# Two full-head attention stages: scores of the next four heads ahead of the older weighted products, and a turn's two left-over copies ahead of the next exponentials

### What does this kernel compute?

```python
def _L0_xattn_ref(q, latent_kv, Wq, Wkv_expand, Wout):
    ...
    scores = jnp.einsum('bhqd,bhkd->bhqk', qh, kh) * inv_sqrt_d
    causal = jnp.tril(jnp.ones((sq, sk), dtype=bool))
    scores = jnp.where(causal, scores, jnp.finfo(scores.dtype).min)
    attn = jax.nn.softmax(scores, axis=-1)
    out = jnp.einsum('bhqk,bhkd->bhqd', attn, vh)
    out = out.transpose(0, 2, 1, 3).reshape(b, sq, H)
    return out @ Wout.T
```

### What was edited?

TensorE's loop now goes by turns. After the scores of turn Q come the transposes of the last two units of turn Q-1, the weighted products of turn Q-1, and then the transposes of the first two units of turn Q. Before, the products of turn Q-1 came after the transposes of units 4Q and 4Q+1. ScalarE's loop takes both copies of the last two units of turn Q-1 ahead of all exponentials of turn Q; before, one exponential stood ahead of each copy. After them it runs exponentials 4Q and 4Q+1, copy 4Q, exponential 4Q+2, copy 4Q+1 (in the second stage), exponential 4Q+3. VectorE's order, the work itself, the tiles and the waits inside each function stay.

```diff
-            for s in range(UNITS + T_LAG):
-                if s < UNITS and s % QUAD == 0:
-                    scores(s // QUAD)
-                if s >= T_LAG:
-                    transposes(s - T_LAG)
-                if s >= OUT_LAG and (s - OUT_LAG) % QUAD == 0:
-                    weighted((s - OUT_LAG) // QUAD)
+            for Q in range(QUADS + 1):
+                if Q < QUADS:
+                    scores(Q)
+                if Q:
+                    transposes(Q * QUAD - 2)
+                    transposes(Q * QUAD - 1)
+                if 0 < Q < QUADS:
+                    weighted(Q - 1)
+                if Q < QUADS:
+                    transposes(Q * QUAD)
+                    transposes(Q * QUAD + 1)
...
-            for s in range(UNITS + T_LAG):
-                if s < UNITS:
-                    exps(s)
-                if s >= T_LAG and (s - T_LAG) % QUAD != ON_DVE:
-                    copies(s - T_LAG)
+            for Q in range(QUADS + 1):
+                if Q:
+                    copies(Q * QUAD - 2)
+                    copies(Q * QUAD - 1)
+                if Q < QUADS:
+                    exps(Q * QUAD)
+                    exps(Q * QUAD + 1)
+                    copies(Q * QUAD)
+                    exps(Q * QUAD + 2)
+                    if ON_DVE is None:
+                        copies(Q * QUAD + 1)
+                    exps(Q * QUAD + 3)
```

More of the change, by code:

```diff
@@ L182, in attention_stage @@
     NET = 2 * QUAD
-    T_LAG, OUT_LAG = 2, 7
     ON_DVE = 1 if drop else None
```

### What did one profiled run look like?

The page is one execution under the profiler, slowest core; times in us unless marked ns, Lnnn a source line. Parts: engine busy times, 40 slices in busy tenths (PEclk is TensorE's granted clock), DMA queues, the critical chain, the costliest instruction groups (busy, mean ns, idle before and its releaser), DMA issues. The chain is left out here.

```text
span 2762.0 us, 33873 instructions
## 1 busy us (share of the span) xinstructions
PE 2459.6 (89%) x11932; PEld 1770.6 (64%) x11932; DVE 1776.4 (64%) x3142; ACT 1217.8 (44%) x1632; POOL 1115.3 (40%) x795
## 2 busy tenths in 40 slices
PE   6689999999878699995799999999999999987646
PEld 3458878887763455553477777777777777753314
DVE  2465666667521444443698888888888888731677
ACT  3222222222110122221377777777777777751522
POOL 0111011111100355542287777776776777770003
PEclk9799999999869799997899999999999999988868
DMA  1110000000000999995300000000000000005000
GB/s 58 37 60 31 31 16 31 31 31 20 27 0 24 267 295 292 305 287 149 111 18 27 22 27 27 28 27 27 28 27 27 27 27 27 10 10 190 1 8 16
DMA packets 87686, 186.93 MB, mean 68 GB/s; under 512 B 12964, under 2 KB 32548, under 8 KB 87025
## 3 DMA queue, kind: packets, MB, share of 16 engines
q1 hardware_dynamic: 72864, 158.47, 17.6%
q0 software_dynamic: 14672, 26.50, 4.8%
HBM read 171.82 MB, written 21.50 MB: 70 GB/s over the span
## 5 line engine op out<-in xcount | busy, mean ns | idle before, releaser
L2573 POOL TENSOR_TENSOR lh_acc<-lh_acc,lh_e 128x512 f32<-128x512 f32 x240 | 363.9, 1516 | 281.8 <-ACT lh_e L2460 271.9
L2667 DVE TENSOR_TENSOR lh_lo<-lh_e,lh_hi 128x1024 fp32r<-128x1024 f32 x256 | 446.4, 1744 | 40.1 <-ACT lh_e L2460 39.9
L2576 POOL TENSOR_TENSOR lh_acc<-lh_acc,lh_e 128x512 f32<-128x512 f32 x240 | 375.9, 1566 | 18.8
L2648 DVE TENSOR_REDUCE lh_nmx<-psum 128x1 f32<-128x512 f32 x512 | 333.7, 679 | 75.0 <-PE psum L2270 74.8
L2457 ACT ACTIVATE lh_hi<-psum 128x1024 fp32r<-128x1024 f32 x256 | 262.6, 1026 | 255.8 <-PE psum L2288 255.7
L2451 ACT COPY psum<-lh_mrow 128x1024 f32<-128x1024 f32 x256 | 262.0, 1024 | 5.9
L2460 ACT ACTIVATE lh_e<-psum 128x1024 f32<-128x1024 f32 x256 | 261.1, 1020 | 3.7 <-POOL lh_acc L2576 3.7
L2299 PE MATMUL psum<-lh_hi,la_kv_hl 128*128 128x512 f32 x512 | 243.7, 476 | 0.5 <-ACT lh_cxT L2466 0.5
L2286 PE MATMUL psum<-lh_qh,la_kvT_hi 128*128 128x512 f32 x512 | 202.4, 395 | 0.0
L2300 PE MATMUL psum<-lh_hi,la_kv_hl 128*128 128x512 f32 x512 | 202.4, 395 | 0.0
L2287 PE MATMUL psum<-lh_qh,la_kvT_lo 128*128 128x512 f32 x512 | 200.8, 392 | 0.0
(11 more groups left out here) (371 smaller groups left out, 4916.3 us busy)
## 6 DMA issues: line engine op xcount, KB each, us to landing
moew_gu<-in_L_ffn_gate_up SPq DMA_DIRECT2D x64, 768.0 KB, 8.3
moew_wd<-in_L_ffn_w_down SPq DMA_DIRECT2D x64, 384.0 KB, 25.2
dn_w<-in_L_attn_W_heads SPq DMA_DIRECT2D x16, 1024.0 KB, 5.2
lh_r<-in_L_xattn_Wq SPq DMA_DIRECT2D x16, 512.0 KB, 3.7
lh_r<-in_L_xattn_Wo SPq DMA_DIRECT2D x16, 512.0 KB, 3.7
lh_r<-in_L_xattn_w_kc_q SPq DMA_DIRECT2D x16, 384.0 KB, 3.1
in_raw_all<-in_ctx SPq DMA_DIRECT2D x16, 256.0 KB, 4.5
ffnw_up<-in_L_ffn_up SPq DMA_DIRECT2D x1, 4096.0 KB, 21.6
```

What stands on the lines that cost most here:

```text
L2573: nc.gpsimd.tensor_tensor(a, a, e[n % 2][:, 0, :], ALU.add).then_inc(S["summing"], 1)
L2576: nc.gpsimd.tensor_tensor(a, a, e[n % 2][:, 1, :], ALU.add).then_inc(S["summed"], 1)
L2648: V.tensor_reduce(nmx[:, t, c:c + 1], src[:, :], AX.X, ALU.max, negate=True).then_inc(S["max_done"], 1)
L2667: V.tensor_tensor(lo[n % 2][:, :, :], e[n % 2][:, :, :], hi[n % 2][:, :, :].bitcast(F32), ALU.subtract).then_inc(S["lo_ready"], 1)
```

### What were the times without the change?

| | |
|---|---|
| time, median of 3 runs | 2770.9 us (2765.91 to 2775.24) |
| profiled execution | 2763.73 us, its span 2762.0 us |
| PE, DVE, ACT busy over the span | 2459.6, 1776.4, 1217.8 us |
| first stage: L449 first and last start | 45.9 and 93.5 us |
| second stage: L449 first and last start | 2550.5 and 2618.2 us |
| second stage, 2550 to 2627 us: a copy L413, a reciprocal L458 | 569 ns, 1757 ns |
| first stage: granted clock by stretches of 7 us from 52 us | 0.76, 1.00, 0.76, 1.00, 0.76, 0.76 |
| second stage: granted clock from 2569, 2579, 2588, 2597, 2607, 2617 us | 0.83, 0.81, 1.00, 0.83, 0.83, 0.83 |

### Did it help?

Run time went down by 1.0%.

The changed kernel takes 2744.52 us (median of 4 runs, 2741.55 to 2747.86), the kernel before 2771.71 us (median of 4, 2765.91 to 2775.24). The ratio is 0.9900 with a 95% interval of 0.9882 to 0.9918: 1.0% faster, about 27 us. The profiled execution took 2747.86 us, its span is 2746.1 us, 15.9 us under the span of before.

A forecast was written before the change was run, and what follows sets the result against it. It took both attention stages to be bound by rings of waits with no engine full. Savings of 15 us in the second and 7 us in the first, together 22 us, gave 2750 us, range 2741 to 2762 us.

The forecast's parts named there:

- The ring of the second stage: Second attention stage, one turn: transposes, copies, exponentials, products and handoffs in sequence, 6.9 us at the full clock, 8.5 with slow products.
- the handoffs: Second attention stage: waits passed between engines in the new turn, put at some 0.5 us.
- the floor: Second attention stage: VectorE's work of 6.6 us a turn, a lower limit just below the new turn's length.
- The clock: Second attention stage: denser TensorE gets the full clock in most turns, 7.3 us on average against 9.9; 8 us if low.
- The tail: End of each attention stage: the last transposes end some 0.5 us later in their turn, a cost of 0.5 us.
- The first stage: First attention stage: turns of 5.3 to 6.6 us, mean 5.5, against 6.75 before; 7 us gained in all.
- The way to the other side: Both attention stages: lower clock over scores and transposes too, about 2 us more per turn, tails 1 us: about 2780 us.

### Why was the prediction right, and where its sizes were off?

The prediction was 2750 us, range 2741 to 2762, faster with a chance of 0.91. The kernel came out at 2744.5 us, 27 us below the kernel before, where 22 us had been forecast.

**The main cause.** Both attention stages are rings of waits, in which no engine was full, and the change shortened the ring. ScalarE makes a turn's two left-over copies while it used to wait for maxima, and TensorE no longer makes two transposes ahead of the weighted products, so in the second stage these start 2.8 us after the masks instead of 5.5 us. A turn there fell from 10.00 us to 6.70 us. Two things did it, about equally, and they were separated by filling TensorE's idle time in the old order with matmuls that nothing reads: that kernel's turn took 8.37 us at the full clock, and it ran at 2755.5 us, 18 us below the kernel before. The one turn of the kernel before that got the full clock took 8.36 us, with no filler. So 10.00 to 8.37 us is the clock (the weighted products 1.9 instead of 3.2 us, the scores 0.9 instead of 1.2 us), and 8.37 to 6.70 us is the order at one and the same clock. In all, the second stage is 21.0 us shorter in the trace and the first 8.8 us. The six turns of the second stage that hold products fell from 58.6 to 39.0 us. At 8.37 us each they would take 50.2 us, so 8.4 us of the fall are the clock and 11.2 us the order; another 1.3 us comes behind the last turn. In the first stage the filler matmuls alone gave 6.0 of the 8.8 us, so there most of the gain is the clock. In both stages together they gave 14.3 of the 29.8 us.

**The ring of the second stage: right path, and a slip in the sum.** The prediction listed the new ring as a transpose, two copies and two pairs of exponentials, a last transpose with its copy, the products and the handoffs, and gave 6.9 us at the full clock, just above VectorE's own work of 6.6 us. Its terms add up to 7.1 us, not 6.9. The ring itself measured 6.61 us in the one turn in which VectorE had no division to make yet (products at 2562.40 and 2569.01), and 6.70 us in the turns behind it, with VectorE busy 9.53 us in 10. So the floor and the ring nearly meet, and the slip happened to bring the figure nearer to the measured one.

**Which half carries it.** With the new order on ScalarE alone the kernel took 2751.0 us, a turn of 7.35 us at the full clock: the two left-over copies run while VectorE masks and takes maxima, and the products can start sooner. With the new order on TensorE alone it became slower, 2782.4 us (ratio 1.0031, 1.0017 to 1.0044), a turn of 10.46 us: the products then wait 3.6 us for copies that still stand behind two exponentials, with two more transposes in front of the next scores. On top of ScalarE's half, TensorE's brings the turn from 7.35 to 6.70 us. TensorE's half moves the products ahead of two transposes; the scores of a turn stood ahead of the older products in the kernel before as well, though the title reads as if that had changed. The prediction had named both moves as one step; its words "start the products right after the older copies" hold only because ScalarE makes those copies early.

**The clock: right in kind, too small in size.** The prediction expected the full clock in most turns of the second stage, 7.3 us on average against 9.9 before. The six turns took 39.0 us after (masks at 2560.71 to 2599.70), 6.5 us each, against 58.6 us before, 9.8 each: 19.6 us instead of the forecast 15.6. Part of that is the start of the stage: with the change in the second stage alone, that stage's second turn took 8.02 us at a granted clock of 0.64, and in the whole change 5.58 us at 1.00. From 2569 us to the end of the stage the granted clock was 1.00, that is 2.4 GHz, where it had been 0.81 to 0.83 in nearly every stretch. The Trainium skill ("TensorE: Matmul & The Clock Gate", Part 1) says that "the default state is throttled, and activity releases the throttle"; the trace with the filler matmuls agrees, since the same order of work ran at 0.91 to 1.00 from 2560 us on once the idle time was filled, though one turn of six still fell to 0.83. The Trainium skill says on the same page ("Loop structure matters more than you think") that the loop nest decides whether the matmuls stay warm; the trace of the change agrees, with 1.00 from 2569 us on and no matmul added.

**The tail: a cost forecast, a gain measured.** The prediction charged 0.5 us to each stage because the last transposes end later in their turn. They do, but in the second stage the last products ahead of them also run at the full clock. From the last masks of the second stage to the projection it took 9.9 us before and 8.6 us after, a gain of 1.3 us. With the old order and the filler matmuls it took 8.3 us: the order costs 0.3 us there, near the 0.5 that was charged, and the clock gives back 1.6 us. This and the 4 us of the turns make the second stage 21 us instead of 15. In the first stage this stretch became 0.3 us longer (5.7 to 6.0 us).

**The first stage: right, a little short.** Forecast 7 us, measured 8.8 us in the trace. Its turn was forecast at 5.3 us at the full clock and came out at 5.1 us (scores at 65.35 and 70.46), with VectorE busy 6.75 us of 7, and before the six turns had averaged 7.0 us (maxima at 49.66 to 91.65), not the 6.75 that was assumed.

**The way to the other side** was a TensorE at the lower clock throughout, put at about 2780 us (2 us more on each of twelve turns and 1 us of tails, on top of 2750 us, is 2775). In the changed kernel the lower clock shows only at the start of each stage, so it had no hold. The one slower kernel was the one with TensorE's order and without ScalarE's, at a granted clock of 0.83 in nearly all of its second stage.

**What the traces don't settle.** The two profiled executions differ by 15.9 us, less than the 29.8 us of the two attention stages, because other stages took 14 us more. A layer that no experiment touched took between 696.7 and 704.6 us in six traces, with no relation to the first stage's length, and with the change in the second stage alone the kernel took 2753.5 us, which is 9 us more than with the whole change and about what the first stage is worth. In all six traces that layer's length is TensorE's busy time and 41.5 to 41.7 us more; the busy time, for the same matmuls, goes from 655.0 to 663.1 us, while VectorE and ScalarE stay within 0.2 us. So the difference lies in how fast TensorE ran. It is read as variation between executions; what sets it stays open. The forecast of 22 us was for the two attention stages; it is 8 us short of their 29.8 us in the traces and 5 us short of the medians.

### What carries over to other kernels?

Where no engine is full, write the ring of one turn with its durations and look for an engine that idles ahead of a wait with ready work standing behind it in program order; here ScalarE had two copies to make in the last part of 4.8 us of idle time. Price the ring at both TensorE clocks, because a shorter ring also makes TensorE denser, and here the clock was worth about as much as the order. Test the two sides of a reordering apart: one of them alone made this kernel slower.

### What did the runs show of the hardware?

Matmuls whose result nobody reads made the old kernel 18 us faster (ratio 0.9936, 0.9915 to 0.9957), placed in idle time only; I had expected 13 us. The longest idle stretch of TensorE in a turn did not tell whether the clock fell: in the second stage of the kernel before it was 2.71 us in turns of 10.00 us, whose products ran mostly at the lower clock, and also in the one turn of 8.36 us at 1.00. In the first stage it was 1.25 us both in turns of 5.9 us at 1.00 and in turns of 7.5 us at 0.77. The same code can also start a stage at different clocks: the second stage in its new order took 52.9 us in one kernel and 55.5 us in another, and the difference lies in its first two turns, at 0.75 and 1.00 in the one and at 0.68 and 0.64 in the other.
